# Six elementwise products of a shared expert on VectorE behind the one-hot tables, none on GpSimd

## What was changed

All six products of the shared part go to VectorE, which reads the linear half from PSUM. The ScalarE copies and the GpSimd products are gone. VectorE takes the products behind the one-hot tables and the token numbers: its table code is cut in two, and the first two products stand between the halves. ScalarE does two Silus ahead of the token tables instead of four. TensorE does two `shared_in` ahead of the counts, and everything else of the shared part behind the window table.

```diff
-ON_POOL = 4
-        act_g = [sb(f"act_g{u}", [P, 512]) for u in range(2)]
 ScalarE
                 nc.scalar.activation(act_s[n % 2][:], bank[n % 2][:], ACT.Silu).then_inc(s["silu0_ready"], 1)
-                if n < ON_POOL:
-                    act.wait_ge(s["in3_done"], n + 1)
-                    nc.scalar.copy(act_g[n % 2][:], bank[2 + n % 2][:]).then_inc(s["u_linear"], 1)
...
-            for n in range(4):
+            for n in range(2):
                 shared_unit(n)
             for T in range(NT):
                 ids_hot(T)
-            for n in range(4, UNITS):
+            for n in range(2, UNITS):
                 shared_unit(n)
 GpSimd
-            def shared_unit(n):
-                pool.wait_ge(s["silu0_ready"], n + 1)
-                pool.wait_ge(s["u_linear"], n + 1)
-                wait(pool, "out0_done", n - 1)
-                pool.tensor_tensor(hid[n % 2][:], act_s[n % 2][:], act_g[n % 2][:], ALU.mult).then_inc(s["hid0_ready"], 1)
...
-            for n in range(ON_POOL):
-                shared_unit(n)
 VectorE
-            def window_table():
+            def window_ranges():
...
+            def window_table():
+
                 dve.wait_ge(s["route_done"], TABLE)
...
-                dve.wait_ge(s["out0_done"], n - 1)
+                wait(dve, "out0_done", n - 1)
                 dve.tensor_tensor(hid[n % 2][:], bank[2 + n % 2][:], act_s[n % 2][:], ALU.mult
                                   ).then_inc(s["hid0_ready"], 1)
...
+            window_ranges()
+            for n in range(2):
+                shared_unit(n)
             window_table()
-            for n in range(ON_POOL, UNITS):
+            for n in range(2, UNITS):
                 shared_unit(n)
 TensorE
                     if j == 1:
-                        wait(pe, "u_linear", n - 1)
+                        wait(pe, "hid0_ready", n - 1)
...
             counts()
-            shared_back(0)
             bases()
-            shared_in(2)
-            shared_back(1)
-            shared_in(3)
-            shared_back(2)
             for T in range(NT):
                 slot_tokens(T)
-            shared_in(4)
-            shared_back(3)
             window_table()
-            shared_in(5)
-            shared_back(4)
-            shared_back(5)
+            for n in range(UNITS):
+                shared_back(n)
+                if n + 2 < UNITS:
+                    shared_in(n + 2)
```

More of the change, by code:

```diff
@@ L330, in audio_tower @@
             h_done act_ready hid_ready hidh_ready hidl_ready y_done g_ready pool_step xn_stored route_done
-            route_ready slots_hot ids_hot tok_ready tab_ready in1_done in3_done silu0_ready u_linear hid0_ready
+            route_ready slots_hot ids_hot tok_ready tab_ready in1_done in3_done silu0_ready hid0_ready
             out0_done lmax_sub lexp parts_ready parts_done rows_ready xtr_done x_copied pairs_done yw_copied ytr_done
```

## The computation

```python
def _L0_ffn_ref(x, gate_w, w1, w3, w2, sw1, sw3, sw2):
    xf = x.reshape(-1, h)                                    # 1024 x 128
    logits = xf @ gate_w.T                                   # 64 experts
    topk_w, topk_idx = jax.lax.top_k(logits, K)              # K = 8
    topk_w = jax.nn.softmax(topk_w, axis=-1)
    expert_flat = topk_idx.reshape(-1)
    order = jnp.argsort(expert_flat)
    group_sizes = jnp.bincount(expert_flat, length=E).astype(jnp.int32)
    tok_ids = (jnp.arange(T * K) // K)[order]
    xg = xf[tok_ids]
    hid = jax.nn.silu(jax.lax.ragged_dot(xg, w1, group_sizes)) * jax.lax.ragged_dot(xg, w3, group_sizes)
    y = jax.lax.ragged_dot(hid, w2, group_sizes)
    y = y * topk_w.reshape(-1)[order][:, None]
    routed = jnp.zeros_like(xf).at[tok_ids].add(y)
    shared = jax.nn.silu(xf @ sw1) * (xf @ sw3) @ sw2        # the shared part
    return (routed + shared).reshape(b, s, h)
```

## The kernel as it stood

| | before |
|---|---|
| median of 3 runs, us | 654.59 (651.49 to 654.76) |
| profiled execution, us | 654.1 |
| its span, us | 652.3 |
| TensorE matmuls busy | 499.3 us (77%) |
| VectorE busy | 390.4 us (60%) |
| ScalarE busy | 218.3 us (33%) |
| GpSimd busy | 230.6 us (35%) |
| mean granted TensorE clock | 0.922 |

### Profiler output for the unedited kernel

One profiled execution on the slowest core, in us unless ns is written; L12 is line 12 of the kernel. 1 busy time (PEld: TensorE's weight loads), 2 busy tenths in 40 slices (PEclk: granted clock), 3 DMA queues, 4 the chain that ended last, 5 costly groups with the idle time before them and its releaser, 6 DMA issues. The chain is left out here.

```text
span 652.3 us, 10186 instructions
## 1 busy us (share of the span) xinstructions
PE 499.3 (77%) x3397; PEld 344.3 (53%) x3397; DVE 390.4 (60%) x807; ACT 218.3 (33%) x456; POOL 230.6 (35%) x233
## 2 busy tenths in 40 slices
PE   5767776799997898768788888504889898778883
PEld 1111111377774465657667888404457565457773
DVE  6778888868987672682322444311855525778671
ACT  0000000377782351533324444300120233567660
POOL 0000000100401237776620677770253100747762
PEclk9899999989998977799999999956999999879795
DMA  9999998320000006465546778418000000276642
GB/s 358 421 413 428 429 429 352 95 71 3 0 2 18 17 3 200 145 191 143 172 134 193 236 245 254 145 52 254 14 0 1 1 0 2 67 217 203 205 157 67
DMA packets 51942, 103.30 MB, mean 158 GB/s; under 512 B 8265, under 2 KB 41165, under 8 KB 47012
## 3 DMA queue, kind: packets, MB, share of 16 engines
q1 hardware_dynamic: 41990, 79.19, 33.9%
q0 software_dynamic: 8192, 21.25, 10.4%
q10 hardware_dynamic: 1718, 2.32, 1.1%
HBM read 96.44 MB, written 7.75 MB: 160 GB/s over the span
## 5 line engine op out<-in xcount | busy, mean ns | idle before, releaser
L951 DVE TENSOR_TENSOR ring<-ring 128x2048 f32<-128x2048 f32 (+2 forms) x41 | 91.6, 2239 | 22.5 <-DMA ring<-in_tok_main 22.5
L1486 PE MATMUL bank<-ring 128*64 128x512 f32 (+1 forms) x320 | 80.6, 628 | 28.2 <-DVE ring L951 28.2
L762 POOL TENSOR_TENSOR rstd<-var_eps,neg_half 128x4 f32<-128x4 f32 x14 | 14.7, 1049 | 220.7 <-DVE var_eps L912 197.8
L818 POOL DMA_INDIRECT pair_rows<-yr,row_i x64 | 62.1, 970 | 46.6 <-DVE yr L1213 31.7
L812 POOL DMA_INDIRECT xr<-xn_rows,tok_i x64 | 64.2, 1003 | 35.5 <-issue 17.4
L1204 DVE TENSOR_TENSOR hid<-bank,act_s 128x512 f32<-128x512 f32 x32 | 22.1, 692 | 88.7 <-ACT act_s L611 83.5
L1696 PE MATMUL bank<-ring,wring 128*128 x512 | 67.5, 288 | 2.1 <-ACT ring L606 2.1
L1486 PEld LDWEIGHTS bank<-ring 128*64 128x64 f32 (+1 forms) x320 | 20.6, 141 | 88.9 <-DVE ring L951 60.6
L1696 PEld LDWEIGHTS bank<-ring,wring 128*128 128x128 f32 x512 | 63.7, 202 | 3.0 <-issue 2.7
L618 ACT COPY YT<-bank 128x128 f32 x128 | 34.1, 267 | 59.2 <-PE bank L1706 48.6
L1706 PE MATMUL bank<-hid,wring 128*128 128x128 f32 x256 | 37.3, 290 | 15.7 <-DVE hid L1204 15.4
(11 more groups left out here) (312 smaller groups left out, 1093.9 us busy)
## 6 DMA issues: line engine op xcount, KB each, us to landing
ring<-in_tok_main SPq DMA_DIRECT2D x38, 1120.0 KB, 11.6
wring<-in_few SPq DMA_DIRECT2D x128, 192.0 KB, 3.2
ring<-pair_rows SPq DMA_DIRECT2D x8, 512.0 KB, 6.0
xr<-xn_rows,tok_i POOLq DMA_INDIRECT x64
pair_rows<-yr,row_i POOLq DMA_INDIRECT x64
x_grouped<-in_empty_rows ACTq DMA_DIRECT2D x1, 967.5 KB, 5.2
ring<-x_grouped SPq DMA_DIRECT2D x15, 64.5 KB, 2.6
few<-in_few SPq DMA_DIRECT2D x4, 192.0 KB
```

What stands on the lines that cost most here:

```text
L818: pool.indirect_dma_start(pair_rows, bass.IndirectOffsetOnAxis(ap=row_i[:, i:i + 1], axis=0), yr[i % AHEAD][:], None).then_inc(rows_moved[ ...
L951: dve.tensor_tensor(w, w, m, ALU.mult).then_inc(s["tok_masked"], 1)
L1486: return pe.matmul(bank[h][S * b2:S * b2 + S, :], src[:, B * D:B * D + S], src[:, 1024 * b2 + 512 * h:1024 * b2 + 512 * h + 512], **flags)
```

## Measured

Change in run time: +2.0%.

The changed kernel took 667.76 us (median of 4 runs, 665.68 to 668.0) against 654.67 us before: a ratio of 1.0202, 95% interval 1.0162 to 1.0242. It is slower by 13 us, about three times the forecast loss of 4.5 us. The profiled execution has a span of 666.2 us against 652.3.

A forecast was written before the change was run, and what follows sets the result against it. The window loop was taken to start when the shared part is added, not when gathers come: 2.8 + 2.6 us (5.5 in all), about 1 us back, so 654.6 + 4.5 = 659.1; predicted 659.0 us, range 655.0 to 662.0.

The forecast's parts named there:

- forecast loss of 4.5 us: Whole kernel: window loop, its scatters and all that follows start 4.5 us later, 654.6 + 4.5 = 659.1 us.
- The tables get faster without GpSimd: Router, VectorE: two tables and a counting step lose about 3 us of stretching; token numbers at about 238.4 instead of 241.41.
- That gain is worth nothing: Before the window loop: gathers come earlier too but are not the limit; the loop starts when the shared part is added.
- The rival: Early windows really wait for gathers and window weights, both 3 to 6 us earlier; about 651.5 us; chance of faster 0.09.
- The moved matmuls cost 2.8 us, and half speed 2.6 more: TensorE behind the window table: last back ends near 254.2, 2.8 us later; some 5 us at half speed cost 2.6 more.
- the sum: Delay ahead of the window loop: 2.8 us at full clock plus 2.6 for half speed, given as 5.5 in all.
- the forecast 241.1 us: Start of the moved shared inputs and backs on TensorE, set by ranges and window table, at about 241.1.
- its terms: Moved matmuls on TensorE: 28 passes, 12.8 us, and 0.3 for the last product; half speed costs 2.6 more.
- A better clock in the first windows gives back 1 us: First windows of the loop: a better TensorE clock may give back about 1 us.
- All that follows starts 4.5 us later and stays as long as it was: From the window loop to the kernel's end: loop, scatters and all that follows start 4.5 us later, giving 659.1 us.

## Review

### Why the prediction was wrong

**The measured outcome and its main cause.** The kernel went from 654.67 to 667.76 us. Of the 13.9 us that the span of the profiled execution grew, 5.2 came where the change acts: four input matmuls (`shared_in`) and six matmuls back (`shared_back`) of the shared part were moved behind the window table, stood there one behind the other on TensorE, and put off the start of the window loop. Another 7.2 came some 260 us later, in the tail of the second attention (from the first to the last of its four normalization roots), which nobody had touched: TensorE's granted clock fell to 0.50 for about 17 us there, so the stretch took 35.1 us instead of 27.9. The other stretches add up to 1.4 us (1.1 ahead of the change, 0.8 between loop start and tail, 1.5 behind the tail, -2.0 at the end).

**The tables get faster without GpSimd: right.** The prediction put the token numbers 3 us earlier, since comparisons of VectorE had been stretched while GpSimd multiplied. They came 3.05 us earlier, with the first stretched table at 0.42 us instead of 1.49. The Trainium skill, in "SBUF — State Buffer", section "SBUF: two separate sides", says that a shared pair of ports is locked for a whole instruction by whichever starts first, a GpSimd operation or a VectorE one such as an operation with two SBUF inputs, and that the other blocks; the trace agrees, with 1.49 us beside a product of GpSimd and 0.42 without.

**That gain is worth nothing: right.** The early token numbers let GpSimd's gathers start 3 us earlier, but the loop waited for the shared part's additions as before, and its first transpose followed the end of the additions directly in both traces (253.36 and 259.73 us). The rival, that the early windows wait for gathers and weights and so swallow the later addition, did not come about: from its first transpose to the first scatter the loop took 105.44 us against 105.17.

**The moved matmuls cost 2.8 us, and half speed 2.6 more: right.** The loop started 5.24 us later, against 5.5 in the sum (its two terms make 5.4). That closeness is in part luck: counted from the same point of the router, the moved matmuls began 0.5 us later than the forecast 241.1 us, and they took 14.9 us where its terms make 15.7. In the first 4.8 us of the moved matmuls the clock was 0.50: a back took 2.07 us and an input 3.37 us, against 1.02 and 1.88 us at full speed, together 2.5 us. With the same six products on VectorE but the matmuls left in their old places, the loop started 2.2 us earlier than before and the kernel took 650.5 us (ratio 0.996, 0.9934 to 0.9986); with the new places and two products still on GpSimd it took 665.9 us (1.0152). So the place of the matmuls cost the time, and not VectorE as the engine of all six products. The Trainium skill, in "TensorE: Matmul & The Clock Gate", section "Part 1: The HAM clock gate (the "warmup" mystery)", states that the throttled clock is the default and that activity releases the throttle; the trace agrees in this part, where the clock was 0.50 behind the slot matmuls of 64 columns and 1.00 in the later moved matmuls.

**A better clock in the first windows gives back 1 us: wrong, but small.** Up to the first scatter the loop's mean clock was a little better, 0.94 against 0.92, but the loop took 105.4 us against 105.2, so nothing was given back. With three matmuls whose results nobody reads put ahead of the loop, its clock was 0.97 and it took 102.6 us.

**All that follows starts 4.5 us later and stays as long as it was: wrong.** This is the step that failed. The sum carried one shift of the loop to the end of the kernel, as if each later stage kept the clock that it had been granted before. The tail did not: it became 7.2 us longer. Its clock does not go with its own instructions alone, nor with the new order and engines alone. The kernel before with eight matmuls added ahead of its loop, whose loop started 4.5 us later, had the tail at 30.8 us. The changed kernel with three matmuls added, whose tail started within 0.4 us of that one (counted from the router), also had 30.8. The changed kernel, a second run of it, and the new order with two products on GpSimd, all starting their tails within 0.2 us of each other, had 35.1 each. With the three matmuls added the changed kernel took 660.0 us (1.0098 times its kernel before) instead of the 667.2 us (1.018 times) of its second measurement. The guess that still more delay would bring the tail back to 27.9 us failed: with eight added matmuls it was 32.3, at 665.2 us.

These runs fit a clock that goes with the start of the tail, but they do not show it: one execution of each kernel was profiled, and 35.1 us was seen only in the new order. What lets the clock fall is open. In all six kernels that lost, it fell during the same thirty-two matmuls of 17 columns ahead of the tail; in the kernel before, and with all six products on VectorE in the old order, these ran at full clock. The Trainium skill, "TensorE: Matmul & The Clock Gate", in its section "HAM oscillation — how this bites in real kernels", puts falls of the clock down to gaps in which TensorE waits. The trace does not show that here: in the changed kernel TensorE is shown busy without a gap from 505 us to the fall at 517 us.

### What to carry to other kernels

Before moving matmuls behind a stage, count them as one row on TensorE with the clock that the trace shows at that point; here the tables came 3 us earlier and released nothing that the loop waited for, and the row of matmuls cost more than 5 us. A delay is not a constant that is carried to the end of the kernel: where a later stage takes longer with the same instructions, compare the granted clock of that stage in both traces before the change itself is blamed, and give the forecast a range that allows for it. An engine's work can be moved without moving the order of another: with VectorE taking all six products, four of them between its table steps, and TensorE in its old order, the kernel became slightly faster (650.5 us, ratio 0.996).

### What was not expected of the hardware

The same instructions of a stage took 27.9, 30.8, 32.3 or 35.1 us, at a mean granted clock of 1.00, 0.93, 0.87 or 0.78, after edits some 260 us ahead of it, and three profiled executions that began it within 0.2 us of each other agreed to 0.01 us. Added work made a kernel faster: three matmuls whose results nobody reads shortened the changed kernel's window loop by 2.8 us and the tail by 4.3.
